# A four-layer graph network: the last layer norm made on rows instead of columns

### Which function is being tuned?

```python
# x: (3125, 128) nodes; h: the fourth layer's normalised state
ffn = jax.nn.gelu(h @ W1 + b1, approximate=False) @ W2 + b2     # 128 -> 512 -> 128
y = x + (h + ffn)
m = jnp.mean(y, axis=-1, keepdims=True)
v = jnp.var(y, axis=-1, keepdims=True)
return (y - m) / jnp.sqrt(v + 1e-5)
```

### What does the change do?

y is turned to rows by TensorE as soon as it is there, into banks 4 to 7; VectorE takes the mean and variance of each row from PSUM (`bn_stats`, `bn_aggr`), GpSimd the power, and VectorE subtracts and scales from PSUM into the row buffer. h + b2 + x is added ahead of the second matmul's end, and y then takes one addition.

```diff
--- before.py
+++ after.py
@@ -429,6 +429,23 @@
                 turn(i, [i * DEPTH + u for u in range(DEPTH)])
             turn(LOOPED, [LOOPED * DEPTH + u for u in range(P_REST)])
 
+        def y_st(c, w):
+
+            at = 128 + (c % 2 * 4 + w) * 6
+            return small[:, at:at + 6]
+
+        def y_mv(c):
+
+            return small[:, 176 + c % 2 * 8:184 + c % 2 * 8].rearrange("p (w k) -> p w k", k=2)
+
+        def y_ve(c):
+
+            return small[:, 192 + c % 2 * 4:192 + c % 2 * 4 + CH[c][1] // P]
+
+        def y_rs(c):
+
+            return small[:, 200 + c % 2 * 4:200 + c % 2 * 4 + CH[c][1] // P]
+
         def new_state(unit, eng, r, c, h_in, h_out):
 
             (c0, cw), b, t = CH[c], c % 2, r * NCH + c + 1
@@ -622,7 +639,10 @@
                     nc.gpsimd.tensor_copy(alE[:, i * WV + (TILES + j):i * WV + (TILES + j + 1), :],
                                           alE[:, ds(t[j], 1), :]).then_inc(ex_x, 1)
             nc.gpsimd.tensor_copy(alE[:, TILES + EXTRA:SLOTS, :], alE[:, 0:SLOTS - TILES - EXTRA, :]).then_inc(ex_x, 1)
-            norm(3)
+            for c in range(NCH):
+                pool.wait_ge(ln_s, NCH * 3 + c + 1)
+                nc.gpsimd.tensor_tensor(y_rs(c), y_ve(c), b_("minus_half").to_broadcast([P, CH[c][1] // P]),
+                                        ALU.pow).then_inc(ln_r, 1)
 
 
         @block.scalar
@@ -840,15 +860,14 @@
             for c, (c0, cw) in enumerate(CH):
                 step(f"gn{c}", nc.scalar.activation(hT[:, c0:c0 + cw], hT[:, c0:c0 + cw], ACT.Identity,
                                                     bias=small[:, 5:6], scale=small[:, 4:5]))
-            for c in range(NCH + 4):
-                for j in range(4 if c < NCH else 0):
+            for c in range(NCH):
+                for j in range(4):
                     cw = CH[c][1]
                     act.wait_ge(s_pe, PE[f"ff{c}_{j}"])
                     if c >= 1:
                         act.wait_ge(s_pe, PE[f"ffo{c - 1}_{j}"])
                     step(f"gelu{c}_{j}", nc.scalar.activation(wk[:, j // 2, j % 2, 0:cw], ps[:, (4 * c + j) % 3, 0:cw],
                                                               ACT.Gelu, bias=b_(f"L3_b1_{j}")))
-                norm(3, c - 1)
 
 
         @block.vector
@@ -1509,15 +1528,51 @@
             step("gn_ms", V.tensor_tensor(small[:, 7:8], small[:, 4:5], small[:, 6:7], ALU.mult))
             after("gn_ms")
             step("gn_shift", V.tensor_tensor(small[:, 5:6], b_("L3_gn_b"), small[:, 7:8], ALU.subtract))
-            for c in range(NCH + 3):
-                norm(3, c - 1, lambda c: None)
+            def rest(c):
+
+                c0, cw = CH[c]
+                dve.wait_ge(s_ac, AC[f"gn{c}"])
+                step(f"hx{c}", V.scalar_tensor_tensor(yT[:, c0:c0 + cw], hT[:, c0:c0 + cw], b_("L3_b2"),
+                                                      xT[:, c0:c0 + cw], ALU.add, ALU.add))
+
+            def rows_stats(c):
+
+                nw = CH[c][1] // P
+                dve.wait_ge(ln_t, NCH * OUTS[3] + c + 1)
+                for w_ in range(nw):
+                    step(f"ys{c}_{w_}", V.bn_stats(y_st(c, w_), ps[:, 4 + c % 4, w_ * P:(w_ + 1) * P]))
+                if c >= 2:
+                    dve.wait_ge(ln_o, NCH * OUTS[3] + c - 1)
+                for w_ in range(nw):
+                    after(f"ys{c}_{w_}")
+                    step(f"ya{c}_{w_}", V.bn_aggr(y_mv(c)[:, w_, :], y_st(c, w_)))
+                after(f"ya{c}_{nw - 1}")
+                V.tensor_scalar(y_ve(c), y_mv(c)[:, 0:nw, 1], EPS, None, ALU.add).then_inc(ln_s, 1)
+
+            def rows_scaled(c):
+
+                nw, b = CH[c][1] // P, c % 2
+                dve.wait_ge(ln_r, NCH * 3 + c + 1)
+                if c >= 2:
+                    dve.wait_ge(ln_dma[b], LN_DMA(3, b) + 16 * (c // 2))
+                for w_ in range(nw):
+                    ins = V.tensor_scalar(tb[:, b, w_ * P:(w_ + 1) * P], ps[:, 4 + c % 4, w_ * P:(w_ + 1) * P],
+                                          y_mv(c)[:, w_, 0:1], y_rs(c)[:, w_:w_ + 1], ALU.subtract, ALU.mult)
+                ins.then_inc(ln_o, 1)
+
+            rest(0)
+            for c in range(NCH + 2):
+                if c + 1 < NCH:
+                    rest(c + 1)
                 if c < NCH:
                     c0, cw = CH[c]
                     dve.wait_ge(s_pe, PE[f"ffo{c}_3"])
-                    step(f"y{c}", V.scalar_tensor_tensor(yT[:, c0:c0 + cw], ps[:, 3, 0:cw], b_("L3_b2"),
-                                                         hT[:, c0:c0 + cw], ALU.add, ALU.add))
-                    after(f"y{c}")
-                    V.tensor_tensor(yT[:, c0:c0 + cw], yT[:, c0:c0 + cw], xT[:, c0:c0 + cw], ALU.add).then_inc(ln_y, 1)
+                    after(f"hx{c}")
+                    V.tensor_tensor(yT[:, c0:c0 + cw], yT[:, c0:c0 + cw], ps[:, 3, 0:cw], ALU.add).then_inc(ln_y, 1)
+                if 1 <= c <= NCH:
+                    rows_stats(c - 1)
+                if c >= 2:
+                    rows_scaled(c - 2)
 
 
 
@@ -1939,6 +1994,16 @@
                 mm(ps[:, 2 + b, 0:cw], wbeta[:, 0, :], gT[:, c0:c0 + cw], stop=False)
                 mm(ps[:, 2 + b, 0:cw], wbeta[:, 1, :], wk[:, 0, b, 0:cw], start=False).then_inc(f_b, 1)
 
+            def turn_y(c):
+
+                c0, cw = CH[c]
+                pe.wait_ge(ln_y, NCH * 3 + c + 1)
+                if c >= 4:
+                    pe.wait_ge(ln_o, NCH * OUTS[3] + c - 3)
+                for j in range(cw // P):
+                    ins = T.transpose(ps[:, 4 + c % 4, j * P:(j + 1) * P], yT[:, c0 + j * P:c0 + (j + 1) * P], ident)
+                ins.then_inc(ln_t, 1)
+
             for k in range(4 * NCH + 2):
                 if k < 4 * NCH:
                     c, j = divmod(k, 4)
@@ -1952,14 +2017,13 @@
                     c, j = divmod(k - 2, 4)
                     cw = CH[c][1]
                     if c >= 1 and j == 0:
-                        pe.wait_ge(s_dv, DV[f"y{c - 1}"])
+                        pe.wait_ge(ln_y, NCH * 3 + c)
                     pe.wait_ge(s_ac, AC[f"gelu{c}_{j}"])
                     step(f"ffo{c}_{j}", mm(ps[:, 3, 0:cw], w("L3_W2", j), wk[:, j // 2, j % 2, 0:cw], start=(j == 0),
                                            stop=(j == 3)))
-                    if j == 1:
-                        norm(3, c - 1)
-            for c in range(NCH - 1, NCH + 3):
-                norm(3, c)
+                    if j == 1 and c:
+                        turn_y(c - 1)
+            turn_y(NCH - 1)
 
 
 GRU_COLS = [f"{L}_{n}" for L in ("L0", "L2") for n in ("bih_r", "bih_z", "bin", "bhh_r", "bhh_z", "bhn")]
```

### What does the profiler show before the change?

How to read it: one execution, slowest core, us unless ns; L and a number is a source line. 1 busy time by engine, 2 the same in 40 slices (tenths; PEclk the granted TensorE clock), 3 DMA queues, 4 the chain that set the end, 5 groups by cost and what they waited for, 6 DMA issues and landing times. The chain is left out here.

```text
span 4369.0 us, 45184 instructions
## 1 busy us (share of the span) xinstructions
PE 2877.3 (66%) x12174; PEld 2171.4 (50%) x12175; DVE 1801.5 (41%) x4737; ACT 442.1 (10%) x719; POOL 2838.1 (65%) x2971
## 2 busy tenths in 40 slices
PE   6565576555765567666667777776555866664697
PEld 3444444444444444444446666644444455654574
DVE  5222242222422224444453333432222666667874
ACT  3000020000200002000011111120000211111333
POOL 5777767777677776777746777557777277775000
PEclk9777787777977778877888999977777888887799
DMA  4112221212221222122212111112112155553340
GB/s 168 52 52 52 53 87 52 53 52 52 88 52 53 53 52 87 53 52 52 52 30 70 52 52 52 40 48 52 53 52 52 47 154 157 157 157 108 106 144 15
DMA packets 143872, 313.44 MB, mean 72 GB/s; under 512 B 49875, under 2 KB 64410, under 8 KB 143290
## 3 DMA queue, kind: packets, MB, share of 16 engines
q0 software_dynamic: 97344, 213.17, 18.1%
q1 hardware_dynamic: 46458, 99.48, 6.5%
HBM read 250.83 MB, written 61.63 MB: 72 GB/s over the span
## 5 line engine op out<-in xcount | busy, mean ns | idle before, releaser
L584 POOL DMA_INDIRECT ring<-m_tab,idx x1612 | 1535.0, 952 | 521.5 <-issue 489.6
L1535 PE MATMUL ps<-nodes,ring 128*128 128x256 f32 (+1 forms) x2816 | 897.2, 483 | 509.6 <-DMA ring<-m_tab,idx 399.1
L1535 PE MATMUL ps<-oh,ring 128*128 128x256 f32 (+1 forms) x2852 | 891.3, 476 | 475.9 <-DMA ring<-m_tab,idx 376.7
L1535 PEld LDWEIGHTS ps<-nodes,ring 128*128 128x128 f32 x2816 | 643.8, 252 | 657.8 <-issue 553.0
L1535 PEld LDWEIGHTS ps<-oh,ring 128*128 128x128 f32 x2852 | 647.8, 250 | 625.5 <-issue 518.1
L584 POOL DMA_INDIRECT ring<-x_tab,idx x806 | 766.6, 951 | 254.4 <-issue 238.9
L1022 DVE TENSOR_SCALAR oh<-iota,dl 128x256 f32<-128x256 f32 x1223 | 373.2, 375 | 941.0 <-PE ps L1535 940.3
L1022 DVE TENSOR_SCALAR nodes<-iota,dl 128x256 f32<-128x256 f32 x1200 | 366.7, 376 | 856.0 <-PE ps L1535 856.0
L584 POOL DMA_INDIRECT ring<-kv_tab,idx x416 | 401.3, 965 | 133.2 <-issue 126.5
L594 POOL TENSOR_TENSOR small<-small,bc 128x4 f32<-128x4 f32 (+1 forms) x28 | 29.6, 1057 | 452.5 <-DVE small L1121 452.5
L1535 PE MATMUL ps<-wpad,rts 128*128 128x128 f32 x832 | 157.1, 366 | 179.8 <-DVE pw L1312 179.8
(11 more groups left out here) (257 smaller groups left out, 2524.7 us busy)
## 6 DMA issues: line engine op xcount, KB each, us to landing
ve_dr<-pw SPq DMA_DIRECT2D x52, 512.0 KB, 3.0
ring<-ve_dr SPq DMA_DIRECT2D x52, 512.0 KB, 3.4
ring<-m_tab,idx POOLq DMA_INDIRECT x1612
m_tab<-ring SPq DMA_DIRECT2D x75, 256.0 KB, 2.1
ring<-x_tab,idx POOLq DMA_INDIRECT x806
ring<-kv_tab,idx POOLq DMA_INDIRECT x416
nodes<-in_xT SPq DMA_DIRECT2D x2, 1600.0 KB, 13.5
kv_tab<-nodes SPq DMA_DIRECT2D x25, 128.0 KB, 1.7
```

What stands on the lines that cost most here:

```text
L584: pool.indirect_dma_start(rows[:, j, :], None, table, bass.IndirectOffsetOnAxis(ap=idx[:, wave * WV + j:wave * WV + j + 1], axis=0)).then_ ...
L1535: return T.matmul(o, lhsT, rhs, start=start, stop=stop, skip_group_check=True)
```

### How fast was the old version?

| what | value |
|---|---|
| median time | 4368.6 us |
| the profiled execution's own time | 4371.13 us |
| its span | 4369.0 us |
| granted TensorE clock, mean of the span | 0.816 |
| TensorE busy, 4300 to 4340 us | 40.00 of 40.00 us, clock 1.00 |
| VectorE busy, 4300 to 4340 us | 10.38 us |
| ScalarE busy, 4300 to 4340 us | 15.76 us |
| GpSimd busy, 4300 to 4340 us | 3.06 us |
| bn_stats of 512 columns, SBUF, in the graph norm (x7) | 3.78 us in all |

### What was predicted before the run?

TensorE's time was taken to bound the last stretch up to the last full group's y, and VectorE the tail. Savings of 7.5 + 0.3 + 3.0 = 10.8 us off 4368.6 gave 4358.0 us, range 4354.0 to 4363.0.

### Faster or slower?

New time over old: 0.9974, so close to no change.

The changed kernel takes 4356.57 us (median of 9 runs, 4352.72 to 4359.0). The kernel before takes 4366.22 (median of 9, the 3 of before among them). The two medians are 9.65 us apart, 0.22%. The ratio on record is 0.9974, with a 95% interval of 0.9966 to 0.9983: 11.4 us, interval 7.4 to 14.8.

A forecast was written before the change was run, and what follows sets the result against it.

The forecast's parts named there:

- TensorE's own time in the feed-forward part: Last 77 us, up to the last full group's y: a TensorE us is a us of time; 7.5 us saved.
- the early part of y: Per group, y takes one operation instead of two before the next group may write; some 0.3 us saved.
- The count of rounds: Before 4349.95 us: old pipeline 5 means, 4 variances, 3 spreads, 2 turns, 9.7 us; new one 5 turns, 2.2.
- The end: From 4349.95 us to the last copy's end: 12.75 us becomes a VectorE tail of 9.7; 3.0 saved.
- The size of a round: In the VectorE tail: 0.29 us for a short operation from PSUM, about 3 us for a round of 13.
- The wait for the row buffer: In the tail, the store of group 4 must free its buffer before group 6's scaling: 2.4 us.
- The way to slower: Short VectorE operations cost 0.6 us apiece, TensorE waits 1.8 per group, tail grows by 11: about 4378 us; chance 0.03.

### Why was the prediction right?

It said 4358.0 us (4354.0 to 4363.0), and the median is 4356.57; it said 10.8 us off, and the traces show 10.9 in the changed stretch, the medians 9.65. It took the 10.8 from 4368.6, the median of 3 runs of the kernel before, which is 4366.22 over 9 runs. So the time came out close in part because a start 2.4 us too high and a saving 1.15 us above the medians' partly cancel.

**The main cause: TensorE's own time in the feed-forward part.** The claim was that a microsecond of TensorE is a microsecond of time up to the last full group, so that dropping the matmuls for means (0.86 us a group), variances (0.81) and spreads (0.44) saves 7.5 us net of the earlier turns, and the early part of y 0.3 more. From ScalarE's first graph-norm operation to VectorE's read of the last full group's W2 sum (group 5), the traces show 57.38 us before and 49.41 after: 7.97 saved, 7.8 said. With 8.44 us of such matmuls put back into the changed kernel, none of them awaited by anyone, this stretch grew by 8.45 us, and the kernel took 4364.48 us, 3.45 below the kernel before timed beside it (4367.93), instead of 9.65 below. In the kernel before, with only the matmuls made smaller and every wait and all other engines' work kept, this stretch shrank by 6.84 us. A pipeline over four engines was replaced by one over three (TensorE, VectorE and GpSimd), but in this stretch the length of the chain was not what cost time.

**The count of rounds.** Of seven groups, the prediction counted only the norm work done before the last full group's sum: 5 means, 4 variances, 3 spreads, less 3 turns that now come earlier. A saving of 2.11 us times six and a quarter groups would have given 13.2 us, too much. The rest of the work lies in the end, where TensorE waits for others and its time is not the measure.

**The end came out by luck.** The prediction added up the way to the last write into a row buffer, 9.7 us after the read of group 5's sum against 12.75, and let the program close as long after that write as before, 6.3 us: 3.0 saved. The last write came after 8.85 us, 3.90 saved, and the close took 7.3, 1.0 given back. What the end follows is another path: GpSimd's power for the last group, whose start lies 9.70 us after the read before and 6.78 in the changed kernel. With it begins GpSimd's closing DRAIN of 9.18 us, and the span ends 9.35 and 9.34 us after that start. That saves 2.92 us of the 19.05 before, nearly the 3.0 said, by a path that the prediction did not have. In all six traces the distance from the last power to the end is 9.34 to 9.40 us, while the last row write lies 5.5 to 7.9 us ahead of the end. No run moved that power alone. What the DRAIN waits for, and whether it would be shorter behind another operation, no run shows.

**The size of a round.** On either path lie rounds of 13 short VectorE operations, the statistics and the scaling of one group. The prediction took 0.29 us for an operation from PSUM and 3.0 for a round. Measured are 0.28 for a statistic, 0.16 for an aggregate and 0.40 for a scaling, which overlap their neighbours by some 0.1, and 2.65 for a round (4344.05 to 4346.70). The Trainium skill, VectorE: DVE Perf Modes, in its section on the TRN2 errata, gives a float32 addition of two tensors as (N + 151)/0.96 ns, measured there at N of 512 and 2048; worked out for 128 columns this makes 291 ns, an estimate. The trace agrees within 5%: the two-tensor operations of 128 columns with one operand in PSUM took 286 ns before (a subtraction and a multiplication) and 278 in the changed kernel (the addition that makes y). The scaling with two per-row operands took 404.

**The wait for the row buffer was put in as 2.4 us of the end.** That is how long after the store's start the last scaling begins (4346.73 to 4349.12), so the size is right, but the end does not hang on it. With four row buffers instead of two that wait fell away and the last write came 0.55 us earlier, yet the program closed 16.16 us after the read of group 5's sum instead of 16.12; GpSimd's last power began 6.76 us after the read instead of 6.78.

**The way to slower**, short VectorE operations at 0.6 us apiece that make TensorE wait, did not come: they took 0.16 to 0.40 us. VectorE was busy 15.16 of the 40 us from 4300 to 4340, and from 4280 us to the end it was idle 31.8 us ahead of its reads of the W2 sum.

**The early part of y** was given 0.3 us in the stretch up to the last full group's sum. With y made in two operations again that stretch grew by 0.24 us, and the end by 1.2. The greater part of its worth is in the end, where GpSimd's last power waits for VectorE's operations in order and began 1.18 us later.

### What carries over to other kernels?

Where one engine fills a stage to the last microsecond, count what it does up to the last big tile and leave the other engines' chain out. Past that point find each engine's last operation and how long the engine takes to close after it: here GpSimd needed 9.3 us from the start of its last small power, and the stores were done 3.9 to 4.2 us ahead of the end in the changed kernel and those built from it, so what to try next is to bring that power forward or move it to another engine (neither was tried), and not a faster last write, which by 0.55 us gained nothing. Statistics and scaling along rows cost VectorE 2.65 us for 512 nodes here and were free while TensorE needed 7.5 for them; in a stage that VectorE fills the same work can't be expected to be free (not tried). And measure a small change from an event near it: the start of this stage moved by 9 us between traces of kernels with the same code ahead of it.

### What was not expected of the hardware?

- The stretch ahead, with the same code in all six kernels, put ScalarE's first graph-norm operation at 4292.57, 4291.27, 4291.20, 4289.04, 4285.13 and 4283.68 us. That spread of 8.9 us in single traces is nearly the size of the whole effect.
- GpSimd's closing DRAIN takes 9.17 to 9.18 us in all six traces, begins as its last power (0.55 us) does, and ends 0.2 us ahead of the span's end. The profile puts SyncE's last wait, 2.6 to 4.2 us, down to TensorE's sequencer, but TensorE's work was done 7 us before the end in the kernel before and 12 in the changed one. That wait ends together with all engines, right behind GpSimd's DRAIN.
- A VectorE subtraction and multiplication with two per-row operands, 128 columns from PSUM, takes 404 ns, where an operation with a second tensor of the same size took 286.
